# Attention steps regrouped: the context of tile t beside the scores of tile t+1, then both halves of the output product of tile t-1

## The chip, the cores and the metric

The kernel runs on one core of a Trainium2 chip. The metric is the device time of one execution in microseconds (us), as the median of several runs. The core has the engines PE (TensorE, matrix products), DVE (VectorE), ACT (ScalarE), POOL (GpSimd) and SP (SyncE, which here only issues transfers), each with an instruction queue of its own that is worked off in order. The engines wait for each other through semaphores.

## The reference

One layer of attention over single tokens with random features, and one layer of a feed-forward network on the half of the tokens that a router picks, each between a layer norm and a residual with a second norm. Input `x` is 4096 tokens of width 1024; there are 16 query heads and 8 key/value heads of 64.

```python
q, k = rope(h @ Wq.T + bq), rope(h @ Wk.T + bk)      # h = layernorm(x)
v = h @ Wv.T + bv
qp, kp = features(q), features(k)        # unit norm, product with R, then sin and cos
kv  = einsum('bhsf,bhsd->bsfd', kp, v)   # within each token, summed over the heads
out = einsum('bhsf,bsfd->bhsd', qp, kv)
x = x + layernorm(out.reshape(b, s, 1024) @ Wo.T + bo)
# then: router scores on layernorm(x), top half of the tokens,
# gelu(x_sel @ w1 + b1) @ w2 + b2, scattered back, layernorm, residual
```

## The kernel before

`attention_phase` first makes the projections and the features (16 sweeps of 8 slots each), which it parks in device memory. Its second part, which the change touches, runs over 32 tiles of 128 tokens (`tiles`), with `t` the step. A tile's work is:

- **laying out** (`lay_out(t)`, line 1075, ACT): the keys `m_kraw` of the tile are copied into `m_kf`;
- **scores** (`scores_of(t)`, line 1217, PE): small 64x64 products of keys `m_kf` and queries `m_qf` into `m_att_ps`, of which there is one buffer;
- **mask** (`mask(t)`, line 889, DVE): `m_att_ps` times `m_own` into `m_att`, of which there are two;
- **context** (`context_of(t)`, line 1232, PE): small 64x64 products of `m_att` and the values `m_vg` into `m_ctx_ps`, one buffer;
- **split** (`context_high`, line 1063, ACT, then `context_low`, line 895, DVE): `m_ctx_ps` into the pair `m_ctx_hi`, `m_ctx_lo`, two buffers;
- **output** (`output(t, h)`, line 1262, PE): for each half h of the width, 24 products of 128x512 into `m_y_ps`;
- **bias and norm** (`add_bias`, lines 907 to 916, DVE; `scale_of`, lines 738 to 744, POOL; `normalise`, line 1057, ACT; `residual`, line 756, POOL), then **route** (`route`, lines 926 to 930, DVE) and the store of the finished rows (`store_x1`, line 637, SP).

Call S(t) the scores, C(t) the context, and O(t,0), O(t,1) the halves of the output. PE runs in step t: S(t), O(t-1,0), C(t), O(t-1,1). The order is written out by hand for every engine, and nothing else sorts the instructions.

SP's program, which the change leaves as it is, sets when inputs come. In its iteration t it issues `load_k(t + 2)`, then `store_x1(t - 2)`, which waits for `residual(t - 2)`, then, behind that wait, `load_block(t // 4 + 1, PARTS[t % 4])`, then the load of rows of x for the residual. A block is what four tiles share: the queries `m_qf` and values `m_vg` of 512 tokens, loaded in four parts of two transfers each (lines 603 and 604), two buffers of each. With `PARTS = ((0,), (1,), (2, 3), ())` the last two parts of block b are issued in iteration 4b-2. S(4b) waits for all eight transfers:

```python
if t % TILES == 0:
    pe.wait_ge(block_in[bk % 2], 16 * BLOCK_DMAS * (bk // 2 + 1))
pe.wait_ge(k_laid, t + 1)
```

In steps 1 to 4 the last feature slots of the first part run beside (`tail_at`: lines 732 on POOL, 842 and 844 on DVE, 1036 on ACT), and in steps 26 to 31 the router's search over three quarters of the tokens (`sure_route`): per step two `settle`/`candidates` pairs on DVE and two counts on PE (line 141). After step 31 the feed-forward phase follows, which starts when the last tile's scores are out.

Of the kernel before, what the change touches and what calls it, by code (L numbers as in the profile page):

```python
# [224 lines left out]
def attention_phase(nc, x, w_qkv_t, b_qk, identity, head_sums, cos_t, sin_t, features, phase, v_bias, w_o_t, own_token, o_bias,  # L225
# [16 lines left out]
    ALL = 2 * SWEEP  # L242
# [12 lines left out]
    tiles = tokens // P  # L255
    SUB = GROUP // 2
    SUBS = GROUP // SUB
# [17 lines left out]
    with ExitStack() as ctx:  # L275
# [506 lines left out]
        def _(dve):  # L782
# [98 lines left out]
            def mask(t):  # L881
                dve.wait_ge(att_done, t + 1)
                if t >= 2:
                    dve.wait_ge(ctx_done, t - 1)
                for r in range(2):
                    src = att_ps[r][:].rearrange("p (nh t a) -> p nh t a", t=PAIRS, a=2)
                    dst = att[t % 2][:, :, :, :, r::2].rearrange("p a t n h -> p (n h) t a")
                    mine = own[:].rearrange("p (t a) -> p t a", a=2).unsqueeze(1).to_broadcast([P, PER_TILE * Q_TILES, PAIRS, 2])
                    last = nc.vector.tensor_tensor(dst, src, mine, ALU.mult)
                last.then_inc(masked, 1)  # L890

            def context_low(t, c):
                rows = slice(c * HEAD, (c + 1) * HEAD)
                dve.wait_ge(ctx_hi_done, SUBS * t + c + 1)
                nc.vector.scalar_tensor_tensor(out=ctx_lo[t % 2][:, rows, :], in0=ctx_ps[c][:].rearrange("p (n x) -> p x n", n=PER_TILE),
                                               scalar=feature_scale, in1=ctx_hi[t % 2][:, rows, :].bitcast(F32),
                                               op0=ALU.mult, op1=ALU.subtract).then_inc(ctx_lo_done, 1)
# [35 lines left out]
            def finish_score(t):  # L933
                at = tile_at(t)
                dve.wait_ge(scale_step, 2 * t + 2)
                dve.wait_ge(scored, t + 1)
                nc.vector.tensor_scalar(scales[:, at, 1:2], moments2[:, at, 0:1], scales[:, at, 0:1], -1.0, ALU.mult, ALU.mult)
                nc.vector.tensor_scalar(scores[:, at:at + 1], raw_scores[:, at:at + 1], scales[:, at, 0:1], br[:], ALU.mult,
                                        ALU.add).then_inc(final, 1)
# [12 lines left out]
                    mask(0)  # L952
            late_slots()
            for t in range(1, tiles + 2):
                if 1 < t < tiles:
                    mask(t)
                r = 2 * (t - FIRST_ROUND)
                if 0 < r <= Router.ROUNDS:
                    sure_route.settle(dve, r - 1, route_count)
                if 0 <= r < Router.ROUNDS:  # L960
                    sure_route.candidates(dve, r)
                if t == TIES:
                    sure_route.ties(dve)
                if t == LISTING:
                    sure_route.places(dve, route_rank)
                    sure_route.hot(dve, 0)
                if t <= tiles:
                    add_bias(t - 1, 0)
                if t < tiles:
                    for c in range(SUBS):  # L970
                        context_low(t, c)
                if 0 <= r < Router.ROUNDS:
                    sure_route.settle(dve, r, route_count)
                    sure_route.candidates(dve, r + 1)
                if t >= 2:
                    route(t - 2)
                if t == TIES:
                    sure_route.choose(dve, route_rank, route_over)
                if t <= tiles:
                    add_bias(t - 1, 1)  # L980
                if t >= 2:
                    finish_score(t - 2)
                if t == SURE_TILES + 1:
                    dve.wait_ge(final, SURE_TILES)
                    sure_route.keys(dve, scores[:, SURE_AT:tiles])
                if t == LISTING:
                    sure_route.write_list(dve, route_list, chosen[:, 0:sure // P], chosen_at[:, 0:sure // P], sure_listed,
                                          GROUP // 2, tiles)
                    nc.vector.memset(first_kept[:, 0:SURE_AT], 0.0)
                    nc.vector.tensor_copy(first_kept[:, SURE_AT:tiles], sure_route.sel[:])  # L990
                for g in tail_at(t):
                    slot(g)

        @block.scalar
        def _(act):
# [59 lines left out]
            def normalise(t):  # L1055
                act.wait_ge(y_rstd_step, 3 * t + 3)
                nc.scalar.activation(y[t % 2][:], y[t % 2][:], ACT.Identity, bias=y_shift, scale=y_rstd).then_inc(y_normed, 1)

            def context_high(t, c):
                act.wait_ge(ctx_done, t + 1)  # L1060
                if t >= 2:
                    act.wait_ge(y_done, HALVES * (t - 1))
                nc.scalar.activation(ctx_hi[t % 2][:, c * HEAD:(c + 1) * HEAD, :], ctx_ps[c][:].rearrange("p (n x) -> p x n", n=PER_TILE),
                                     ACT.Copy, scale=feature_scale).then_inc(ctx_hi_done, 1)

            def lay_out(t):
                act.wait_ge(k_in[t % 2], 32 * (t // 2 + 1))
                if t == 0:
                    for b in range(2):
                        act.wait_ge(v_stored[b], 16 * blocks * TILES // 2)  # L1070
                if t == 1:
                    act.wait_ge(mm_done, ALL)
                if t >= 2:
                    act.wait_ge(att_done, t - 1)
                nc.scalar.activation(kf[t % 2][:], kraw[t % 2][:].rearrange("p g (n t) -> p n t g", t=SUB), ACT.Copy).then_inc(k_laid, 1)
# [34 lines left out]
            for t in range(1, tiles + 2):  # L1110
                tail = tail_at(t)
                for g in tail[:1]:
                    slot(g)
                if t >= 2:
                    normalise(t - 2)
                if t + 1 < tiles:
                    lay_out(t + 1)
                if t < tiles:
                    for c in range(SUBS):
                        context_high(t, c)  # L1120
                for g in tail[1:]:
                    slot(g)

        @block.tensor
        def _(pe):
# [61 lines left out]
            def slot(g):  # L1187
                if g < ALL:
                    product(g)
                if g == TILES - 1:  # L1190
                    pe.wait_ge(consts_in, 16 * 5)
                if batch_at(g) is not None:
                    norms(batch_at(g))
                if g >= TILES - 1 and front_at(g) is not None:
                    transposes(front_at(g))
                for e in units_at(g):
                    unit(e)
                if g == FIRST_SCORES:
                    scores_of(0)
                if g == ALL - 1:  # L1200
                    context_of(0)

            def scores_of(t):

                bk, first = t // TILES, t % TILES * P
                if t:
                    pe.wait_ge(masked, t)
# [3 lines that stand above are left out]
                for n in range(PER_TILE):  # L1211
                    for c in range(SUBS):
                        m = SUBS * n + c
                        tok = slice(first + m * SUB, first + (m + 1) * SUB)
                        for r in range(2):
                            half = slice(r * HEAD, (r + 1) * HEAD)
                            last = nc.tensor.matmul(att_ps[r][c * HEAD:(c + 1) * HEAD, n * HEAD:(n + 1) * HEAD],
                                                    kf[t % 2][half, m, :, :], qf[bk % 2][half, :, tok], start=True, stop=True)
                last.then_inc(att_done, 1)
# [47 lines left out]
            for g in range(ALL):  # L1267
                slot(g)
            slot(ALL)
            for t in range(1, tiles + 1):  # L1270
                if t < tiles:
                    scores_of(t)
                if t == 1:
                    slot(ALL + 1)
                output(t - 1, 0)
                if t < tiles:
                    context_of(t)
                output(t - 1, 1)
                if t == LISTING:
                    sure_route.list_part(pe, 0, route_list)  # L1280
# [702 lines left out]
```

## Time and profile before

| | us |
|---|---|
| median of 3 runs | 2855.82 |
| lowest, highest | 2855.62, 2856.27 |
| the profiled execution | 2858.37 |
| its span in the trace | 2856.6 |
| mean granted TensorE clock | 0.984 of full speed |

Times below are of the profiled execution, from its span's start. A row of the timeline gives start, duration, engine, line and operation, then output and inputs by tile, how many instructions are merged, and in brackets how long the engine had been idle and who released it. PE rows with 64x64 are the small products; each shows twice the instructions of the code.

### The profile page before, as it was taken

What the parts mean: (1) busy time and instruction counts of PE and PEld (TensorE: products, weight loads), DVE (VectorE), ACT (ScalarE), POOL (GpSimd) and SP (SyncE); (2) the same over time, 40 slices, a digit from 0 to 9 for tenths busy, and PEclk for the clock granted to TensorE, in tenths of its full rate; (3) what the DMA queues carried; (4) which work ended last, traced back from release to release, by engine and by line L of the source; (5) the groups of instructions that cost most, each with busy time, mean ns of one, the idle gap of its engine ahead of it and who ended that gap; (6) DMA issues with size and microseconds to landing.
All of it is one profiled execution on the core that took longest, in us unless ns stands there. A gap on an engine that the chain in (4) does not pass through costs nothing.

```text
span 2856.6 us, 41087 instructions
## 1 busy us (share of the span) xinstructions
PE 2753.9 (96%) x15924; PEld 2170.4 (76%) x15924; DVE 1652.6 (58%) x2443; ACT 803.3 (28%) x1046; POOL 409.5 (14%) x463
## 2 busy tenths in 40 slices
PE   7999999999998899999599999999999999999997
PEld 6777777666665788887478878888887888888885
DVE  6777666777777666679444544444463444434444
ACT  2322233334345333332422212122142122122112
POOL 0111110112111443433400010000021000000003
PEclk9999999999999999999799999999999999999998
DMA  6565433455565877783511121111144111111112
GB/s 212 173 214 175 162 104 97 148 172 168 158 190 155 206 184 167 180 181 89 182 53 52 45 81 46 51 51 44 44 126 140 49 49 49 44 51 51 44 45 59
DMA packets 216211, 320.90 MB, mean 112 GB/s; under 512 B 50624, under 2 KB 116800, under 8 KB 216064
## 3 DMA queue, kind: packets, MB, share of 16 engines
q1 hardware_dynamic: 202928, 281.64, 34.0%
q0 software_dynamic: 7952, 27.81, 3.4%
q10 hardware_dynamic: 5184, 9.44, 1.1%
q8 instruction: 99, 1.62, 0.3%
q14 instruction: 48, 0.39, 0.1%
HBM read 234.51 MB, written 84.31 MB: 112 GB/s over the span
## 4 chain that ended last, share of the span: by engine, by line
PE 25%; issue 23%; POOL 1%; ACT 1%; DMA 1%; DVE 0%; SPq 0%; POOLq 0%; ACTq 0%
PE f_h_ps L1849 13%; PE f_o_ps L1871 12%; DMA out_x<-f_acc,chosen 0%; PE f_h_ps L1810 0%; POOL out_x L1497 0%; POOL out_x L1543 0%; ACT f_xt_hi L1723 0%; DMA f_raw<-in_w 0%; POOL f_var_eps L1475 0%; POOL f_rows L1484 0%; POOL f_rstd L1479 0%; ACT f_acc L1687 0%; ACT f_act_out L1714 0%; PE f_o_ps L1810 0%; PE f_o_ps L203 0%
## 5 line engine op out<-in xcount | busy, mean ns | idle before, releaser
L1588 DVE TENSOR_TENSOR f_acc<-f_o_ps,f_acc 128x512 f32<-128x512 f32 x512 | 345.9, 689 | 231.9 <-PE f_o_ps L1871 231.2
L1871 PE MATMUL f_o_ps<-f_w_hi,f_h_hi 128*128 128x512 f32 x1024 | 401.2, 392 | 11.9 <-DVE f_acc L1588 10.1
L1849 PE MATMUL f_h_ps<-f_xt_hi,f_w_hi 128*128 128x512 f32 x1024 | 401.5, 392 | 3.6 <-DVE f_xt_lo L1599 3.6
L1871 PE MATMUL f_o_ps<-f_w_lo,f_h_hi 128*128 128x512 f32 x1024 | 400.1, 391 | 0.0
L1871 PE MATMUL f_o_ps<-f_w_hi,f_h_lo 128*128 128x512 f32 x1024 | 400.1, 391 | 0.0
L1849 PE MATMUL f_h_ps<-f_xt_hi,f_w_lo 128*128 128x512 f32 x1024 | 399.0, 390 | 0.0
L1849 PE MATMUL f_h_ps<-f_xt_lo,f_w_hi 128*128 128x512 f32 x1024 | 399.0, 390 | 0.0
L1705 ACT ACTIVATE f_w_hi<-f_raw 128x1024 fp32r<-128x1024 f32 x128 | 135.2, 1056 | 880.6 <-DMA f_raw<-in_w 874.2
L827 DVE SCALAR_TENSOR_TENSOR p_stacked<-p_mm,p_bias,p_cs 64x512 f32<-64x512 f32 x384 | 287.7, 749 | 129.5 <-ACT p_squares L1022 53.4
L1576 DVE TENSOR_TENSOR f_w_lo<-f_raw,f_w_hi 128x1024 fp32r<-128x1024 f32 x128 | 156.3, 1221 | 334.4 <-ACT f_w_hi L1705 334.4
L1871 PEld LDWEIGHTS f_o_ps<-f_w_hi,f_h_hi 128*128 128x128 f32 x1024 | 193.3, 189 | 54.1 <-DVE f_acc L1588 11.4
L1849 PEld LDWEIGHTS f_h_ps<-f_xt_hi,f_w_hi 128*128 128x128 f32 x1024 | 192.7, 188 | 43.6 <-DVE f_xt_lo L1599 4.4
L1871 PEld LDWEIGHTS f_o_ps<-f_w_hi,f_h_lo 128*128 128x128 f32 x1024 | 193.2, 189 | 40.6
L1871 PEld LDWEIGHTS f_o_ps<-f_w_lo,f_h_hi 128*128 128x128 f32 x1024 | 193.4, 189 | 39.9
L1849 PEld LDWEIGHTS f_h_ps<-f_xt_hi,f_w_lo 128*128 128x128 f32 x1024 | 192.5, 188 | 40.5
L1849 PEld LDWEIGHTS f_h_ps<-f_xt_lo,f_w_hi 128*128 128x128 f32 x1024 | 192.7, 188 | 39.1
L1581 DVE TENSOR_TENSOR f_h_lo<-f_act_out,f_h_hi 128x512 fp32r<-128x512 f32 x128 | 88.6, 692 | 223.5 <-ACT f_h_hi L1717 222.6
L1165 PE MATMUL p_mm<-p_h_hi,region_a_hi 128*128 128x512 f32 x512 | 206.0, 402 | 0.0
L1165 PE MATMUL p_mm<-p_h_hi,region_a_lo 128*128 128x512 f32 x512 | 202.2, 395 | 0.0
L1165 PE MATMUL p_mm<-p_h_lo,region_a_hi 128*128 128x512 f32 x512 | 202.2, 395 | 0.0
L732 POOL TENSOR_TENSOR p_stage<-p_stage,p_spread 128x512 f32<-128x512 f32 x96 | 126.6, 1335 | 444.7 <-DMA p_spread<-norm_scratch 400.3
L1475 POOL TENSOR_SCALAR f_var_eps<-f_moments 128x1 f32<-128x1 f32 x16 | 7.7, 480 | 1058.2 <-DVE f_moments L1571 1057.6
(242 smaller groups left out, 4344.6 us busy)
## 6 DMA issues: line engine op xcount, KB each, us to landing
f_raw<-in_w SPq DMA_DIRECT2D x128, 512.0 KB, 3.6
p_spread<-norm_scratch SPq DMA_DIRECT2D x192, 128.0 KB, 3.9
feat_scratch<-p_stage SPq DMA_DIRECT2D x96, 256.0 KB, 3.0
p_xt<-in_x SPq DMA_DIRECT2D x32, 512.0 KB, 4.0
m_kraw<-feat_scratch SPq DMA_DIRECT2D x64, 256.0 KB, 7.4
m_qf<-feat_scratch SPq DMA_DIRECT2D x32, 512.0 KB, 5.5
m_xr<-in_x SPq DMA_DIRECT2D x32, 512.0 KB, 7.9
out_x<-m_xr SPq DMA_DIRECT2D x32, 512.0 KB, 4.5
```

What stands on the lines that cost most here:

```text
L732: nc.gpsimd.tensor_tensor(stage[stage_of(e)][:], stage[stage_of(e)][:], spread[e % SPREADS][:], ALU.mult).then_inc(scaled, 1)
L827: last = nc.vector.scalar_tensor_tensor(out=stacked[n % STACKS][j][c * HEAD:(c + 1) * HEAD, :], in0=mm[g % MM_BANKS][rows, :], scalar=bias ...
L1165: last = nc.tensor.matmul(bank[:], a, b, start=(k == 0 and t == 0), stop=(k == KT - 1 and t == 2))
L1475: nc.gpsimd.tensor_scalar(var_eps[:], moments[b][:, 1:2], LN_EPS, None, ALU.add).then_inc(scaled, 1)
L1576: nc.vector.tensor_tensor(lo, src, hi.bitcast(F32), ALU.subtract).then_inc(piece_l, 1)
L1581: nc.vector.tensor_tensor(h_lo[q % 2][:, f, :], act_out[f][:], h_hi[q % 2][:, f, :].bitcast(F32), ALU.subtract).then_inc(h_l, 1)
L1588: nc.vector.tensor_tensor(acc[at], o_ps[j % O_BANKS][:], acc[at], ALU.add).then_inc(added, 1)
L1705: nc.scalar.activation(hi, src, ACT.Copy).then_inc(piece_h, 1)
L1849: last = nc.tensor.matmul(h_ps[b][f][:], a, w, start=(k == 0 and t == 0), stop=(k == KT - 1 and t == 2))
L1871: last = nc.tensor.matmul(o_ps[j % O_BANKS][:], a, b, start=(f == 0 and t == 0), stop=(f == FT - 1 and t == 2))
```

## The change

PE's order in a step becomes C(t), S(t+1), O(t-1,0), O(t-1,1). S(1) and the last feature slot go ahead of the loop, and step 1 runs O(0,0), C(1), S(2), O(0,1). DVE takes `context_low(t)` and `mask(t+1)` at the head of its iteration (in iteration 1 behind the first `add_bias`). ACT takes `context_high(t)` first, then `normalise(t-2)` and `lay_out(t+2)`, a tile further on than before. The programs of SP and POOL are unchanged, and no instruction is added or removed.

```diff
@@ DVE
             for t in range(1, tiles + 2):
-                if 1 < t < tiles:
-                    mask(t)
+                def parts_and_mask():
+                    if t < tiles:
+                        for c in range(SUBS):
+                            context_low(t, c)
+                    if t + 1 < tiles:
+                        mask(t + 1)
+                if t > 1:
+                    parts_and_mask()
...
                 if t <= tiles:
                     add_bias(t - 1, 0)
-                if t < tiles:
-                    for c in range(SUBS):
-                        context_low(t, c)
+                if t == 1:
+                    parts_and_mask()
@@ ACT
-                if t >= 2:
-                    normalise(t - 2)
-                if t + 1 < tiles:
-                    lay_out(t + 1)
+                if t == 1:
+                    lay_out(2)
                 if t < tiles:
                     for c in range(SUBS):
                         context_high(t, c)
+                if t >= 2:
+                    normalise(t - 2)
+                if t + 2 < tiles:
+                    lay_out(t + 2)
@@ PE
             slot(ALL)
+            scores_of(1)
+            slot(ALL + 1)
             for t in range(1, tiles + 1):
-                if t < tiles:
-                    scores_of(t)
                 if t == 1:
-                    slot(ALL + 1)
-                output(t - 1, 0)
+                    output(0, 0)
                 if t < tiles:
                     context_of(t)
+                if t + 1 < tiles:
+                    scores_of(t + 1)
+                if t > 1:
+                    output(t - 1, 0)
                 output(t - 1, 1)
```

PE in step 7, up to the first scores of block 2, before:

```order
L1217 MATMUL m_att_ps<-m_qf,m_kf 64x64 [waits m_k_laid,m_masked]
L1217 MATMUL m_att_ps<-m_qf,m_kf 64x64 x31
L1262 MATMUL m_y_ps<-region_a_hi,m_ctx_hi 128x512 [waits m_y_added,m_ctx_lo_done]
...
L1232 MATMUL m_ctx_ps<-m_att,m_vg 64x64 [waits m_ctx_lo_done,m_masked]
L1232 MATMUL m_ctx_ps<-m_att,m_vg 64x64 x31
L1262 MATMUL m_y_ps<-region_b_hi,m_ctx_hi 128x512 [waits m_y_added,m_ctx_lo_done]
...
L1217 MATMUL m_att_ps<-m_qf,m_kf 64x64 [waits m_k_laid,m_block_in0,m_masked]
```

PE in step 7 after (the scores are line 1224, the context line 1239, the output line 1269 there):

```order
L1239 MATMUL m_ctx_ps<-m_att,m_vg 64x64 [waits m_ctx_lo_done,m_masked]
L1239 MATMUL m_ctx_ps<-m_att,m_vg 64x64 x31
L1224 MATMUL m_att_ps<-m_qf,m_kf 64x64 [waits m_k_laid,m_block_in0,m_masked]
L1224 MATMUL m_att_ps<-m_qf,m_kf 64x64 x31
L1269 MATMUL m_y_ps<-region_a_hi,m_ctx_hi 128x512 [waits m_y_added,m_ctx_lo_done]
...
L1269 MATMUL m_y_ps<-region_b_hi,m_ctx_hi 128x512 [waits m_y_added,m_ctx_lo_done]
```

S(8), with its wait for the whole of block 2 (`m_block_in0`), has moved from the head of step 8 into step 7, ahead of O(6,0) and O(6,1); it stands directly behind C(7).

ACT in steps 6 and 7, before (line 1057 is `normalise`, 1075 `lay_out`, 1063 `context_high`):

```order
L1057 ACTIVATE m_y0<-m_y0,m_y_small 128x1024 [waits m_y_rstd_step]
L1075 ACTIVATE m_kf1<-m_kraw1 128x1024 [waits m_att_done,m_k_in1]
L1063 ACTIVATE m_ctx_hi0<-m_ctx_ps0 128x512 [waits m_y_done,m_ctx_done]
L1063 ACTIVATE m_ctx_hi0<-m_ctx_ps1 128x512 [waits m_y_done,m_ctx_done]
L1057 ACTIVATE m_y1<-m_y1,m_y_small 128x1024 [waits m_y_rstd_step]
```

and after (1062, 1080 and 1068):

```order
L1068 ACTIVATE m_ctx_hi0<-m_ctx_ps0 128x512 [waits m_y_done,m_ctx_done]
L1068 ACTIVATE m_ctx_hi0<-m_ctx_ps1 128x512 [waits m_y_done,m_ctx_done]
L1062 ACTIVATE m_y0<-m_y0,m_y_small 128x1024 [waits m_y_rstd_step]
L1080 ACTIVATE m_kf0<-m_kraw0 128x1024 [waits m_att_done,m_k_in0]
L1068 ACTIVATE m_ctx_hi1<-m_ctx_ps0 128x512 [waits m_y_done,m_ctx_done]
```

The split now leads each step on ACT, and beside `m_ctx_hi0` it is the other buffer of keys, `m_kf0`, that is laid out: the tile after the next.

## Rows read from the trace of the kernel before

**Rows 1.** The page, part 1: busy time of each engine.
```profile
PE 2753.9 (96%) x15924; PEld 2170.4 (76%) x15924; DVE 1652.6 (58%) x2443; ACT 803.3 (28%) x1046; POOL 409.5 (14%) x463
```
**Rows 2.** Windows: length, busy PE, PEld, DVE, ACT, POOL, granted clock, DMA share, GB/s.
```profile
995.20:1267.00 271.80, 271.80 (x3521) 218.18 (x3520) 183.47 (x320) 86.23 (x80) 106.90 (x120) 1.00 0.79 177
1267.00:1339.20 72.20, 71.13 (x905) 57.13 (x904) 69.61 (x146) 21.21 (x20) 25.84 (x29) 1.00 0.57 132
```
**Rows 3.** Timeline, PE: the end of a half, C(17), the next half, S(18).
```profile
1151.19 0.40 PE L1262 MATMUL m_y_ps<-region_a_hi,m_ctx_lo 128*128 128x512 f32 x1
1151.52 1.16 PE L1232 MATMUL m_ctx_ps<-m_att,m_vg 64*64 64x64 f32 x64
1152.61 0.50 PE L1262 MATMUL m_y_ps<-region_b_hi,m_ctx_hi 128*128 128x512 f32 x1
1152.95 0.39 PE L1262 MATMUL m_y_ps<-region_b_lo,m_ctx_hi 128*128 128x512 f32 x1
...
1153.18 0.39 PE L1262 MATMUL m_y_ps<-region_b_hi,m_ctx_lo 128*128 128x512 f32 x1
...
1158.31 1.16 PE L1217 MATMUL m_att_ps<-m_qf,m_kf 64*64 64x64 f32 x64
```
**Rows 4.** Timeline, other engines in step 18, up to the keys' load.
```profile
1161.45 1.25 ACT L1057 ACTIVATE m_y<-m_y,m_y_small 128x1024 f32<-128x1024 f32 x1 [7.61 <-POOL m_y_small L744]
...
1162.78 2.41 POOL L756 TENSOR_TENSOR m_xr<-m_xr,m_y 128x1024 f32<-128x1024 f32 x1 [1.36 <-ACT m_y L1057]
...
1165.21 0.57 SPq L637 DMA_DIRECT2D out_x<-m_xr  x1
...
1169.21 0.47 SPq L604 DMA_DIRECT2D m_vg<-v_scratch  x1
...
1172.02 1.28 SPq L617 DMA_DIRECT2D m_kraw<-feat_scratch  x2
```
**Rows 5.** Landing of the last `m_vg` transfer of blocks 2, 3, 4 (and 5), 6, 7.
```profile
DMA to landing us min/median/max: 8.3/8.3/8.3
...
DMA to landing us min/median/max: 7.7/7.7/7.7
...
DMA to landing us min/median/max: 7.2/7.2/7.2
...
DMA to landing us min/median/max: 8.5/8.5/8.5
...
DMA to landing us min/median/max: 7.1/7.1/7.1
```
**Rows 6.** Timeline, PE: first work behind its waits in steps 1 to 5.
```profile
921.14 0.76 PE L1262 MATMUL m_y_ps<-region_b_hi,m_ctx_hi 128*128 128x512 f32 x1 [3.99 <-ACT p_stage L1032]
...
929.52 1.16 PE L1217 MATMUL m_att_ps<-m_qf,m_kf 64*64 64x64 f32 x64
...
952.49 1.16 PE L1232 MATMUL m_ctx_ps<-m_att,m_vg 64*64 64x64 f32 x64 [2.49 <-DVE m_att L889]
...
972.18 1.99 PE L1232 MATMUL m_ctx_ps<-m_att,m_vg 64*64 64x64 f32 x64 [6.02 <-DVE m_att L889]
...
981.68 1.16 PE L1217 MATMUL m_att_ps<-m_qf,m_kf 64*64 64x64 f32 x64
```
**Rows 7.** Windows behind those waits, columns as in rows 2.
```profile
920.00:921.10 1.10, 0.00 (x0) 0.00 (x0) 1.10 (x1) 1.10 (x3) 0.00 (x0) 0.57 0.64 238
...
950.10:952.40 2.30, 0.00 (x0) 0.00 (x0) 2.30 (x4) 1.77 (x3) 0.00 (x0) 1.00 1.19 285
```
**Rows 8.** Timeline: keys laid out for tile 2, block 1's last transfer.
```profile
920.89 1.98 ACT L1075 ACTIVATE m_kf<-m_kraw 128x1024 f32<-128x1024 f32 x1
...
946.69 0.47 SPq L604 DMA_DIRECT2D m_vg<-v_scratch  x1
```
**Rows 9.** Landing of all transfers of `m_kraw`.
```profile
DMA to landing us min/median/max: 3.7/7.4/9.5
```
**Rows 10.** Instruction groups by line, steps 6 to 25: the mask.
```profile
L889 DVE TENSOR_TENSOR m_att<-m_att_ps,m_own 128x512 f32<-128x512 f32 x40 | 40.3, 1092 | 0.1
```

## The prediction

> **What bounds the kernel now.** The busy times come first: PE 96%, DVE 58%, everything else less [rows 1]. The attention steps lie between 929 and 1369 us. Taken by stage, PE has no idle time at all at full clock in steps 6 to 25, where DVE works 183 of 272 us [rows 2]; in the router's steps 26 to 30 DVE is busy 69.6 of 72.2 us and PE loses a little. So PE is the bound, and the next question is what its time consists of. The closest view of PE shows it [rows 3]: large products start 0.23 us apart (1152.95, 1153.18), but around a small group the starts are 0.33 us (large to first small), 1.09 us (small group to first large) and 0.34 us (to the second large). Together 1.76 us, where two plain distances would be 0.46: a small group costs 1.30 us of PE. A half step is 24 large products and a small group, 1158.31 - 1151.52 = 6.79 us, a step 13.58 us. That is "busy" time in the records, yet part of it is the change from one shape of product to the other.
>
> **Part 1, small groups side by side.** Both groups of a step are followed by one change of shape instead of two. The 64 small records last 1.16 us in all, and one of them lasts 0.22, so they stream in about 0.94 us; the weight loads, read in the same way, give 0.90. The second of two adjacent groups should therefore add 0.90 to 0.96 us instead of 1.30: 0.34 to 0.40 saved, I take 0.38. A step becomes 13.20 us. From step 5 to step 30 there are 26 such pairs: 26 x 0.38 = **-9.9 us** (-8.8 to -10.4). All of it is on PE and so on the path. Step 31 has one small group less, since all scores have moved a step forward: **-1.3 us**, the 1.3 that step 1 has more, which is counted there.
>
> **Part 2, what S(t+1) now waits for.** The scores have moved ahead by 12 us and more, their inputs have not. Three kinds of input:
>
> The mask: DVE's iteration t now starts with `context_low(t)` and `mask(t+1)`. The mask is two instructions of 1.09 us [rows 10] behind S(t+1) and the split; with S(t+1) done 2.1 us into the step and the split about 1.4 us later it is ready at some 5.6 us, and C(t+1) asks for it at 13.2. Covered by over 7 us.
>
> The keys: `lay_out(t+2)` stands in ACT's iteration t. SP issues its load in the worst case 1172.02 - 1158.31 = 13.7 us after the start of the step before [rows 4], 0.5 us into step t, and it lands within 9.5 us [rows 9]; ACT's copy (2.0 us, [rows 8]) is done at 12 us, and S(t+2) comes at 14.3. Nothing, with 2 us of room.
>
> The block: here is no cover. Take E for the moment at which O(t-3,1) is done and step t = 4b-2 starts, 1158.31 for b = 5. First the bias on DVE, the scale on POOL, `normalise` (E+3.1), `residual` (E+4.5) and only then SP's `store_x1` at E+6.9, behind which the last two parts of the block are issued, the last one at E+10.9 [rows 4]. It takes 8.3, 7.7, 7.2, 7.2, 8.5 and 7.1 us to land for blocks 2 to 7 [rows 5] (7.2 twice); the six last issues lie between E+10.6 and E+11.0, and the landings are at E+19.2, 18.3, 18.2, 18.1, 19.4 and 18.0. Before, S(4b) came at E+27.2, so 8 us and more of this was hidden by step 4b-1. After, C(4b-1) starts at E+13.2 and S(4b) directly behind it, at E+14.25, or E+14.5 in the router's step. The chain up to SP doesn't get shorter: on ACT `context_high(t)` now goes ahead of `normalise`, but it ends at E+2.3, before the scale is there at E+3.1. The six waits are 4.9, 4.0, 3.9, 3.8, 5.1 and 3.5 us: **+25.2 us**. Behind S(4b) in PE's queue stand both halves of O(4b-2), and so everything. If landings are as short as the shortest of these (7.1) or as long as the longest (8.5), each wait is 3.7 or 5.1, in sum 22 to 31.
>
> **Part 3, the clock.** While PE waits, its clock can fall. It did in two waits of these steps [rows 6, 7]: after 3.99 us the clock was at 1.2 GHz (0.57 over the last 1.1 us of the wait), and the 24 products took 929.52 - 921.14 = 8.38 us instead of 5.5, 2.9 lost; after 6.02 us C(4) and O(3,1) took 9.50 instead of 6.79, 2.7 lost. Over a wait of 2.49 us it stayed at 1.00, 2.4 GHz, and C(3) took 1.16 us, where C(4), behind the long wait, took 1.99. The new waits are 3.5 to 5.1 us, nearer to the one of 3.99: I take a fall in all six, at 2.8 each: **+16.8 us** (0 to +17). The Trainium skill ("TensorE: Matmul & The Clock Gate", the section on HAM oscillation) says that a transfer waited for once per pass of a loop brings the clock down in every pass; it would charge all six too, and the wait of 2.49 us is the one row here that held.
>
> **Part 4, steps 1 to 4.** These are irregular. S(2) now stands between C(1) and O(0,1) and needs `lay_out(2)`, which ACT ends at 920.89 + 1.98 = 922.87 [rows 8]; O(0,1) had started at 921.14. Step 2 so starts 1.7 + about 1.2 us late, at 932.4 instead of 929.52, and step 3 at 945.6. The last transfer of block 1 was issued at 946.69 [rows 8], shifts by the same 2.9 us to 949.6 and lands some 7.6 us later, 957.2: S(4), due at 946.7, waits over 10 us. Then 12.1 us of the step and 2.8 for the clock: step 4 starts at 972.1 and step 5 at 985.3, against 981.68 before: **+3.6 us**. The waits for the mask in steps 3 and 4 (2.49 and 6.02 us) go away, since the mask no longer stands behind `route`, but the wait for the block takes their place.
>
> **Part 5, the router's steps.** The second window of rows 2 runs from S(26) to S(31) and is 72.2 us long; five plain steps are 67.9, and eight counts, each taken as one more place of 0.23 us, 1.8. Of the 2.5 us left over the rank products of step 30 need a few tenths, the rest is waiting for DVE, whose order is looser afterwards: **-2.2 us** (0 to -4, with the end of step 31).
>
> **Sum:** -9.9 - 1.3 + 25.2 + 16.8 + 3.6 - 2.2 = +32.2 us. The feed-forward phase moves as a whole. The profiled execution (span 2856.6, time 2858.37) becomes 2890.6; it lies 2.55 over the median, so the median 2855.82 becomes **2888 us**.
>
> **Rivals.**
> *The clock holds* in the new waits, all or most: 3.5 us lies between 2.49, where it held, and 3.99, where it fell. 2888 - 16.8 = 2871. For it speaks that four of six waits are 4.0 us or less.
> *The block is there in time*, and the change is faster. It decides at one point: the last `m_vg` has to land by E+14.25, under 3.4 us after its issue at E+10.9. Then parts 2 and 3 vanish and 2855.8 - 9.9 - 1.3 + 3.6 - 2.2 = 2846. Against it: none of the six took less than 7.1, behind other transfers in the same queue. The Trainium skill ("DMA: Bandwidth & Descriptors", the anatomy of one DMA, gpsimd path) fits 2.0 us plus bytes at 436 GB/s, an estimate of 2.6 us for these 256 KB, and by that no wait would be left; the rows here are on SP's queue and show three times as much.
> *The groups don't merge*: PE may empty itself between C(t) and S(t+1) too, as they read other tiles and write other banks. No row shows two small groups in succession. Then part 1 is 0 and the time 2898.
> *A further wait*: the keys have 2 us of room where SP's queue is longest. If `lay_out` comes 4 us later than I have it, S waits 2 us in the seven steps behind a block's last transfers, 14 us more, 2902.
>
> **How the numbers follow.** Forecast as summed 0.62; clock holds 0.15; block in time 0.07; no merging 0.08; a further wait 0.05; some balance of these near the old time 0.03. The range 2866 to 2900 takes in the forecast with its bounds (waits 22 to 31 us, some clock falls missing), the held clock and the case without merging: 0.85, and leaves out the rest. What a measurement tells from no change is about 0.2%, 5.7 us. Faster 0.07, the same 0.03, slower 0.90.
>
> **What would show it.** In the trace after: PE rows of the scores of tiles 8, 12, 16, 20, 24 and 28 with 3.5 to 5 us of idle time, and 10 at tile 4; the granted clock at half behind them, and the rest of that step near 15 us instead of 12.1; undisturbed steps of 13.2 us, and 2.2 us from a C(t) to the first large product. Undisturbed steps of 13.58 would mean that nothing merges. No idle time at those tiles would mean that I misread the load's place in SP's queue or its landing, and the forecast falls with it.

## The result: slower, and the profile after

The changed kernel takes 2882.58 us, the median of 4 runs (2881.59 to 2884.30); the kernel before, beside it, 2855.72 (2854.66 to 2856.27). The ratio is 1.0095, with a 95% interval of 1.0082 to 1.0107: 26.9 us slower, where 32.2 were forecast.

The busy times of the page hardly move against [rows 1], and PE has even 1.5 us less of it. PE's waits are idle time, and what the fallen clock adds to its busy time the pairs take off again, so the busy table can't show where the new time is.

```profile
span 2879.8 us, 41088 instructions
...
PE 2752.4 (96%) x15924; PEld 2176.3 (76%) x15924; DVE 1644.9 (57%) x2443; ACT 805.8 (28%) x1046; POOL 411.2 (14%) x463
```

The view of the waits of PE from step 5 to the end of the attention shows it. Columns: engine, what it computes, its line, what released it, us in total, times, longest.

```profile
PE m_att_ps L1224 <- issue: 24.2, 6, 6.1
```

Six waits at the scores (the only other one in these steps is of 0.6 us). Before there was none in the first window of [rows 2]. "issue" means that no compute engine released PE. The timeline shows what did. Here are PE and SP's queue around the opening of block 2 (step 6 starts with C(6) at 992.11, the E of the prediction):

```profile
992.11 1.16 PE L1239 MATMUL m_ctx_ps<-m_att,m_vg 64*64 64x64 f32 x64
...
993.10 1.11 PE L1224 MATMUL m_att_ps<-m_qf,m_kf 64*64 64x64 f32 x64
...
994.14 0.51 PE L1269 MATMUL m_y_ps<-region_a_hi,m_ctx_hi 128*128 128x512 f32 x1
...
999.01 0.57 SPq L637 DMA_DIRECT2D out_x<-m_xr  x1
...
1003.00 0.47 SPq L604 DMA_DIRECT2D m_vg<-v_scratch  x1
...
1005.35 1.16 PE L1239 MATMUL m_ctx_ps<-m_att,m_vg 64*64 64x64 f32 x64
...
1010.18 1.16 PE L1224 MATMUL m_att_ps<-m_qf,m_kf 64*64 64x64 f32 x64 [3.67 <-issue]
...
1024.22 1.16 PE L1239 MATMUL m_ctx_ps<-m_att,m_vg 64*64 64x64 f32 x64
```

How long the last transfer of the block took to land, alone, for tile 8 and for tile 12:

```profile
DMA to landing us min/median/max: 7.1/7.1/7.1
...
DMA to landing us min/median/max: 9.5/9.5/9.5
```

The store of x1 comes at E+6.9 and the block's last transfer at E+10.9, both as in [rows 4]; it lands 7.1 us later, at 1010.1, and S(8) starts at 1010.18. It is the same at every opening: for tiles 8 to 28 the last transfer is issued between E+10.8 and E+10.9, takes 7.1, 9.5, 6.8, 7.7, 7.1 and 6.9 us, and S(4b) starts 0.05 to 0.13 us behind its landing. At tile 4 too it starts 0.12 us behind it. The Trainium skill ("DMA: Bandwidth & Descriptors", the anatomy of one DMA, gpsimd path) gives an estimate of 2.6 us for a transfer of this size; this trace doesn't agree, it shows 7.1 on SP's queue, as [rows 5] did.

The undisturbed step reads off the same rows: C(6) to C(7) is 13.24 us, S(7) starts 0.99 behind C(6), and the first large product follows at 994.14, 2.03 behind C(6). The groups merge.

The other block openings, and tile 4:

```profile
950.66 1.99 PE L1224 MATMUL m_att_ps<-m_qf,m_kf 64*64 64x64 f32 x64 [8.69 <-issue]
...
1071.10 1.99 PE L1224 MATMUL m_att_ps<-m_qf,m_kf 64*64 64x64 f32 x64 [6.06 <-issue]
...
1130.86 1.98 PE L1224 MATMUL m_att_ps<-m_qf,m_kf 64*64 64x64 f32 x64 [3.29 <-issue]
...
1189.70 1.98 PE L1224 MATMUL m_att_ps<-m_qf,m_kf 64*64 64x64 f32 x64 [4.26 <-issue]
...
1249.14 1.16 PE L1224 MATMUL m_att_ps<-m_qf,m_kf 64*64 64x64 f32 x64 [3.63 <-issue]
...
1307.34 1.26 PE L1224 MATMUL m_att_ps<-m_qf,m_kf 64*64 64x64 f32 x64 [3.27 <-issue]
```

The clock fell at each of them, but not each time in the same way. Windows over the wait at tile 8 and what follows it, columns as in rows 2:

```profile
1008.50:1010.10 1.60, 0.00 (x0) 0.00 (x0) 0.08 (x1) 1.23 (x1) 0.29 (x1) 1.00 1.07 241
1010.10:1012.00 1.90, 1.82 (x66) 1.69 (x67) 0.60 (x1) 0.00 (x0) 1.90 (x1) 0.82 1.16 161
1012.00:1014.00 2.00, 2.00 (x7) 1.54 (x6) 1.37 (x2) 0.00 (x0) 0.18 (x1) 0.50 0.97 188
1014.00:1016.00 2.00, 2.00 (x9) 1.64 (x8) 0.00 (x0) 1.42 (x1) 0.00 (x0) 0.82 0.95 227
```

At tile 8 the clock is full to the end of the wait, goes to half (0.50) only after the scores have run, and comes back within the next 4 us. The scores' own length tells the two kinds apart: 1.16 us (1.26 at tile 28) where the fall came later, 1.98 or 1.99 where the group itself ran at 1.2 GHz.

**Where the 26.9 us are.** Counted from the first context product (896.46 before, 892.70 after) and then from the start of step 5 to the start of step 31 (S in the kernel before, C in the one after):

| stretch or term | forecast | measured |
|---|---|---|
| start of step 5 (85.22 us before, 86.19 after) | +3.6 | +1.0 |
| 26 pairs of groups, 13.59 to 13.22 us a step | -9.9 | -9.5 |
| six delays of S(4b), each from 0.98 behind C(4b-1) | +25.2 | +25.25 |
| rest of these six steps over an undisturbed one (clock) | +16.8 | +11.6 |
| a stall in steps 13 and 14 | none | +1.1 |
| router's steps up to step 31 | -2.2 | -1.4 |
| step 31 to the end | -1.3 | -1.05 |
| sum | +32.2 | +27.0 |

An undisturbed step is 13.22 us, and 13.69 where it is step 27 with the router's counts (so long it is in the runs below in which nothing waits there). The steps 5 to 31 last 357.55 us before and 384.59 after, +27.04, which the five middle terms fill. The stall is one that the prediction had no term for: in step 13 PE stands still for 0.6 us between two products of one half at full clock, and steps 13 and 14 take 14.12 and 13.39 us. The two profiled spans differ by only 23.2, since the phase ahead of the attention was 3.8 us shorter in the second one. Its length varies from run to run (the first context product comes between 891.4 and 896.5 us in the traces of this case), so that the sum of the table meets the 26.9 of the medians to 0.1 is partly luck.

### The profile page after: what moved, and what is told of

Its sections match the earlier page's. It is cut to its first block, busy times and chain, and to the rows that moved or that the text cites. A ratio compares the mean times of both kernels' runs of the same rounds, so it can differ in the third digit from the quotient of the medians.

```text
span 2879.8 us, 41088 instructions
## 1 busy us (share of the span) xinstructions
PE 2752.4 (96%) x15924; PEld 2176.3 (76%) x15924; DVE 1644.9 (57%) x2443; ACT 805.8 (28%) x1046; POOL 411.2 (14%) x463
## 3 DMA queue, kind: packets, MB, share of 16 engines
q8 instruction: 99, 1.62, 0.3%
## 4 chain that ended last, share of the span: by engine, by line
PE 25%; issue 23%; POOL 1%; ACT 1%; DMA 1%; DVE 0%; SPq 0%; POOLq 0%; ACTq 0%
PE f_h_ps L1859 12%; PE f_o_ps L1881 12%; DMA out_x<-f_acc,chosen 0%; PE f_h_ps L1820 0%; DMA f_raw<-in_w 0%; POOL out_x L1507 0%; POOL out_x L1553 0%; ACT f_xt_hi L1733 0%; POOL f_rows L1494 0%; POOL f_var_eps L1485 0%; POOL f_rstd L1489 0%; ACT f_acc L1697 0%; ACT f_act_out L1724 0%; PE f_o_ps L1820 0%; ACT f_h_hi L1727 0%
## 5 line engine op out<-in xcount | busy, mean ns | idle before, releaser
L1881 PE MATMUL f_o_ps<-f_w_hi,f_h_hi 128*128 128x512 f32 x1024 | 401.0, 392 | 12.3 <-DVE f_acc L1598 10.7
L1715 ACT ACTIVATE f_w_hi<-f_raw 128x1024 fp32r<-128x1024 f32 x128 | 135.3, 1057 | 882.0 <-DMA f_raw<-in_w 876.3
```

The source lines that it names most:

```text
L1715: nc.scalar.activation(hi, src, ACT.Copy).then_inc(piece_h, 1)
L1881: last = nc.tensor.matmul(o_ps[j % O_BANKS][:], a, b, start=(f == 0 and t == 0), stop=(f == FT - 1 and t == 2))
```

## The experiments

In the expectations "the changed kernel" is the one after. No run leaves anything out of the computation; the one with the filler adds products that nobody reads.

**Is it the block, and only the block?** The same kernel, with the block's four parts asked for in the first two of the four steps:

```diff
-    PARTS = ((0,), (1,), (2, 3), ())
+    PARTS = ((0, 1), (2, 3), (), ())
```

> The changed kernel with one line altered: the parts of the next block are loaded in SP's iterations 4b-4 and 4b-3 of a block (two parts in each) instead of 4b-4, 4b-3 and 4b-2. If S(4b) waits for the block's last transfers (my theory), all the waits at tiles 8 to 28 go, 25.2 us in the trace after, and with them the clock's 11.6 us, and most of the 10 us and more at tile 4: 2882.6 - 36.8 = 2846, and down to 2835 with tile 4. If the wait before S(4b) is for something else that comes once in four steps (the keys or the mask), the time stays within 5 us of 2882.6. If the earlier burst of transfers delays the keys, waits of ACT's layout appear at the tiles behind it and the time stays above 2850.

Measured: 2843.35 us (2839.11 to 2846.81), ratio to the kernel before 0.995 [0.9933, 0.9967]. The scores of tiles 8 to 28 now start directly behind their context product and the change becomes a gain. So they had waited for the block and for nothing else. But two waits of another kind appear, for the keys of tiles 6 and 7, where more transfers are under way:

```profile
973.06 1.16 PE L1224 MATMUL m_att_ps<-m_qf,m_kf 64*64 64x64 f32 x64 [1.13 <-ACT m_kf L1080]
...
992.40 1.99 PE L1224 MATMUL m_att_ps<-m_qf,m_kf 64*64 64x64 f32 x64 [5.88 <-ACT m_kf L1080]
```

This was the rival of a further wait. It doesn't show in the changed kernel, yet the room of 2 us given to the keys there is small enough that another order of loads uses it up.

A third interruption, of 1.26 us, is neither for the block nor for the keys: it lies inside S(12), behind 59 of its 64 records.

```profile
1062.62 0.34 PE L1224 MATMUL m_att_ps<-m_qf,m_kf 64*64 64x64 f32 x5 [1.26 <-issue]
```

It is of the kind of the stall in step 13. Ten such stalls, of 0.3 to 1.3 us each, stand between 960 and 1380 us in seven of the traces, and each ends 2.4 to 3.0 us behind the start of a packet of the instruction queue q8, which in the changed kernel moves one every 11 us or so (35 between 990 and 1370 us). That PE waited for its program there fits, and wasn't tried apart.

The same edit in the kernel before:

> The kernel before with the same earlier loads as in the run before. There S(4b) came 8 us after the block had landed, so no wait can go: 2855.7, within 3 us. If the earlier loads are worth something by themselves (or harm the keys or the store of finished rows), it moves by more than that, and the gain of the earlier loads in the changed order must be read less this.

Measured: 2852.80 us (10 runs, 2844.72 to 2854.97), ratio 0.9985 [0.9975, 0.9994]: 3 us less. The early block alone isn't the gain of the run above.

**What does the clock cost?** Cheap products into unused columns fill the wait, so PE stays busy while the data come no sooner:

```diff
                     context_of(t)
+                if (t + 1) % TILES == 0 and t < 27:
+                    for _ in range(18):
+                        nc.tensor.matmul(route_ps[:, P:4 * P], wo_hi[0][:, 0, 0:P], wo_hi[0][:, 1, 0:3 * P], start=True, stop=True)
                 if t + 1 < tiles:
```

> The changed kernel with 18 further products of 128x384 (about 3 us at full clock) into unused columns of a bank between C(4b-1) and S(4b), for the tiles 4 to 24: PE works through most of its wait, and waits for the same transfers. It measures the clock's share alone. If the clock's fall costs what I read from the trace after (1.8, 2.3, 1.5, 2.7, 1.6 us at tiles 8 to 24, about 2 at tile 4), the waits stay and 8 to 12 us go: 2871 to 2875. If the time behind the waits is lost to something else (products held by other engines), nothing changes, 2882; if the fillers outlast the waits, it is slower than 2882.6.

Measured: 2872.36 us (2870.93 to 2874.08), ratio 1.0057 [1.0041, 1.0074], so 10.2 us less than the changed kernel. The same transfers are waited for, only with a busy engine (at tile 8 the delay is 3.60 us where it was 3.85):

```profile
1006.62 1.16 PE L1239 MATMUL m_ctx_ps<-m_att,m_vg 64*64 64x64 f32 x64
1007.71 3.42 PE L1286 MATMUL m_route_ps<-region_a_hi 128*128 128x384 f32 x18
1011.20 1.16 PE L1224 MATMUL m_att_ps<-m_qf,m_kf 64*64 64x64 f32 x64
```

The filled openings are tiles 4 to 24, six of them; tile 28 isn't filled. In the changed kernel the clock costs 1.80, 2.33, 1.52, 2.72 and 1.62 us at tiles 8 to 24, 10.0 in sum. With the filler, what these five steps take beyond 13.22 us and their delay is 0.3 us in sum: that is the clock's share, gone. Tile 4 still waits 5.14 us behind its filler and keeps 1.4 of its 2.8. The 10.2 us of the medians aren't this alone. In the trace the five delays are 2.6 us shorter as well and the stall of steps 13 and 14 is missing, and against that the unfilled tile 28, whose last transfer took 9.8 us to land, costs 4.2 us more. These happen to cancel in good part, so the price is better read from the steps than from the medians.

**Does the price follow the queue?** The block later still, behind the loads of x:

```diff
-                if t < tiles - TILES:
-                    load_block(t // TILES + 1, PARTS[t % TILES])
...
                 if 3 <= t and t - 3 + XR < tiles:
                     load_x(t - 3 + XR)
+                if t < tiles - TILES:
+                    load_block(t // TILES + 1, PARTS[t % TILES])
```

> The changed kernel, with load_block moved behind the loads of rows of x in SP's iteration: the same bytes, the last transfer of a block issued and landed some 2 to 2.5 us later. If S(4b) waits for exactly that landing, each of the seven waits grows by it: 2882.6 + 14 to 17 = 2898, with waits of 5.5 to 6.5 us in the trace at tiles 8 to 28. If something else ended those waits too, less than 5 us.

Measured: 2899.07 us (2897.58 to 2900.13), ratio 1.0155 [1.0138, 1.0172]. The waits at tiles 8 to 28 are 4.66, 7.18, 5.09, 6.60, 5.83 and 5.88 us, 35.2 in sum instead of 24.2. The time came out as expected, 16.5 us more, the waits only in part: they grow by 1.0 to 2.6 us, 13.0 with tile 4, and S(4b) again starts 0.06 to 0.14 us behind the landing each time. The last transfer is issued only 0.4 to 1.2 us later, between E+11.3 and E+12.0; the rest is that it takes longer, 8.8 to 9.5 us to its landing. Another 2.7 us in the trace are steps 6 and 14, each with a stall inside the scores. The block's last transfer for tile 8 now stands behind `out_x` and `m_xr`:

```profile
1003.74 0.57 SPq L637 DMA_DIRECT2D out_x<-m_xr  x1
1004.42 0.56 SPq L628 DMA_DIRECT2D m_xr<-in_x  x1
...
1008.11 0.48 SPq L604 DMA_DIRECT2D m_vg<-v_scratch  x1
```

**And the other way?** The block ahead of the store of x1, whose wait for the residual was what held SP up to E+6.9:

```diff
-                if t >= 2:
-                    store_x1(t - 2)
                 if t < tiles - TILES:
                     load_block(t // TILES + 1, PARTS[t % TILES])
+                if t >= 2:
+                    store_x1(t - 2)
```

> The changed kernel with one pair of lines exchanged in SP's iteration: load_block before store_x1, so that the block's transfers no longer stand behind a store that waits for the end of tile t-2's chain. My theory says that what costs is the place behind that wait (E+6.9): the last transfer is then issued before E+3 and landed by E+11, ahead of S(4b) at E+14.25. All waits at tiles 4 to 28 go, 25.2 + 11.6 and some 10 at tile 4, and as the loads stay spread over three steps, the keys' waits of the run with two parts in each step (1.1, 5.9 and 1.3 us there) go as well: 2836, a few us below that run's 2843. If instead the amount loaded in so few steps is what is too much, it is no better than that run.

Measured: 2836.80 us (2834.53 to 2841.35), ratio 0.9939 [0.9919, 0.9958], as expected to a microsecond. The last transfer is now issued between E+1.7 and E+2.3 for tiles 12 to 28 and lands by E+10.0, where S(4b) comes at E+14.2; for tile 8 it is E+6.3 and E+13.0, just in time. From step 5 on neither block nor keys are waited for, and only a stall of 0.71 us inside S(12) is left (the 1.3 us that the expectation counts among the keys' waits of the first run were such a stall too). In steps 1 to 4 two waits are left:

```profile
921.22 1.99 PE L1224 MATMUL m_att_ps<-m_qf,m_kf 64*64 64x64 f32 x64 [9.45 <-ACT m_kf L1080]
...
946.80 1.16 PE L1224 MATMUL m_att_ps<-m_qf,m_kf 64*64 64x64 f32 x64 [1.77 <-issue]
```

Together these three runs move one thing, the place of the block's transfers in SP's queue, and the time goes 2899, 2883, 2837. The place behind the store is what was expensive: it kept the block waiting for a residual it doesn't need.

**Only the scores of a new block later.** Here S(4b) stands between the two halves, at these tiles alone:

```diff
+                if (t + 1) % TILES == 0:
+                    output(t - 1, 0)
                 if t + 1 < tiles:
                     scores_of(t + 1)
-                if t > 1:
+                if t > 1 and (t + 1) % TILES:
                     output(t - 1, 0)
```

> The changed kernel, with S(4b) between O(4b-2,0) and O(4b-2,1) again for the eight tiles that open a block; everywhere else C and S stay side by side, and loads are as in the changed kernel. S(4b) then comes 5.5 us later, at E+19.9, where E is the start of step 4b-2; the landings are at E+18.0 to 19.4. My theory: the waits at tiles 8 to 28 go but for tenths, and 5.5 of the 8.7 us at tile 4; 7 pairs less side by side cost 0.38 us each: 2882.6 - 25.2 - 11.6 - 5 + 3 = 2844. If the wait belongs to the keys or the mask (one buffer later in ACT's and DVE's order), S meets it in both places and the time stays above 2860.

Measured: 2849.17 us (7 runs, 2843.60 to 2852.06), ratio 0.9974 [0.9962, 0.9985], 5 us over the expectation. The waits for the block are gone at tiles 8 to 28, and 1.46 us are left at tile 4. But the keys of tiles 6 and 7 now come late, by 1.39 and 2.28 us, the second time with the clock down (the wait for those of tile 2, 7.06 us here, was there before):

```profile
991.89 1.99 PE L1224 MATMUL m_att_ps<-m_qf,m_kf 64*64 64x64 f32 x64 [2.28 <-ACT m_kf L1080]
```

The expectation had costed the block alone; as soon as it no longer sets the pace, the keys and the router's counts (two waits, 2.8 us) do. Steps 5, 6 and 27 take 8.1 us more than undisturbed ones.

**The keys of tile 2.** The wait of 9.45 us is the longest left. This kernel is the one of 2836.8 with `lay_out(2)` moved ahead on ACT, before the last weight pieces:

```diff
                 root(batch_at(ALL))
+                lay_out(2)
                 for i in pieces_at(ALL + 1):
...
-                if t == 1:
-                    lay_out(2)
```

> The run with load_block before store_x1, and lay_out(2) moved on ACT to a place where it sat idle for 3 us, ahead of the last weight pieces, so that S(2) needn't wait 9 us behind C(1). O(0,1) behind S(2) waits for the last feature drain in any case, some 8 us after C(1); so of the 9.15 us only S(2)'s own time and 2 us more are to be had: 3 to 4 us less than the run with the exchange alone, about 2832. If step 1 is held by the drain and the weights alone, it is the same within 1 us.

Measured: 2836.28 us (2834.35 to 2841.74), ratio 0.9942 [0.9924, 0.9961]. The 3 to 4 us aren't there. The step itself did what it should: S(2) starts at 909.81, directly behind C(1), and C(1) to C(2) shrinks from 20.05 to 16.71 us. Two steps on it is given back:

```profile
943.36 1.99 PE L1223 MATMUL m_att_ps<-m_qf,m_kf 64*64 64x64 f32 x64 [3.44 <-issue]
```

PE reaches S(4) earlier and waits longer for block 1, 3.44 instead of 1.77 us, and now the clock falls. C(3) to C(4) takes 18.32 instead of 15.22 us: 3.3 won, 3.1 lost. The wait for the keys had hidden the block.

**What is the pair of groups worth?** S(t+1) between the halves in steps 2 to 25, everything else as in the first experiment:

```diff
+                if 1 < t < 26:
+                    output(t - 1, 0)
                 if t + 1 < tiles:
                     scores_of(t + 1)
-                if t > 1:
+                if t >= 26:
                     output(t - 1, 0)
```

> The run with early blocks (two parts in each of two iterations, 2843.35), with S(t+1) between O(t-1,0) and O(t-1,1) in steps 2 to 25, so that no two small groups stand side by side there. It prices the first part of my sum alone: 24 pairs at 0.38 us each, 9.1 us slower, 2852.5 (8.2 to 9.6), and steps of 13.6 us in place of 13.22. It could come out a little better where the keys were late, as S comes 5.5 us later in the step. If the gain is not from the change of shape, it stays at 2843.

Measured: 2842.17 us (2840.11 to 2842.98), ratio 0.9957 [0.9941, 0.9974], against 2843.35: no difference, where 9 us were expected. The step does change by what was expected, 13.60 against 13.22:

```profile
991.58 1.16 PE L1224 MATMUL m_att_ps<-m_qf,m_kf 64*64 64x64 f32 x64 [1.28 <-ACT m_kf L1080]
...
998.38 1.16 PE L1239 MATMUL m_ctx_ps<-m_att,m_vg 64*64 64x64 f32 x64
...
1005.18 1.16 PE L1224 MATMUL m_att_ps<-m_qf,m_kf 64*64 64x64 f32 x64
```

But S(7), half a step later, waits 1.28 us for the keys and not 5.88, and the clock stays up. From C(5) to C(25) side by side takes 275.19 us and apart 273.35: the pairs win 7.6, and the late keys, the clock and the stall in S(12) lose 9.4. To price the pair without late keys, the same was done on the kernel of 2836.8, together with the order of loads alone in the kernel before:

> The changed kernel with the block's transfers issued ahead of the store of x1, and with S(t+1) moved behind O(t-1,0) in steps 2 to 25, so that in these steps the two small groups stand apart as in the kernel before. It prices the pairing where neither the block nor the keys are late. Theory (a pair saves 0.38 us, as steps of 13.22 against 13.60 us show): 24 pairs x 0.38 = 9.1 us more than with the groups side by side under the same order of loads (2836.8), so about 2846; the wait of 1.8 us at tile 4 goes as well, which takes up to 2 off: 2844 to 2846. Rival (what the side-by-side groups win on PE is lost elsewhere, and the gain of that run over the kernel before came from the looser order of DVE or of the first steps alone): the same 2837, within 2 us. Undisturbed steps 13.60 either way.

> The unchanged kernel with only the order of SP's queue changed: the parts of the block are issued ahead of the store of x1, as in the changed kernel of 2836.8 us. Theory: its PE has no wait for the block in tiles 8 to 28, so nothing is won there; only the irregular steps 1 to 4 may shift: 2855.7, within 4 us. Rival (the order of the loads by itself carries the gain of that run): about 2840 or less.

Measured: 2840.53 us (2839.15 to 2843.49), ratio 0.9951 [0.9939, 0.9963], for the groups apart, and 2847.56 us (9 runs, 2846.06 to 2850.39), 0.9973 [0.9964, 0.9983], for the kernel before with the new order of loads. Both expectations missed, the first one halfway between its theory and its rival, and the second between its own two.

Rows of the groups apart, and windows over 320 us of its steps:

```profile
919.89 1.98 PE L1224 MATMUL m_att_ps<-m_qf,m_kf 64*64 64x64 f32 x64 [7.43 <-ACT m_kf L1080]
...
928.83 1.16 PE L1239 MATMUL m_ctx_ps<-m_att,m_vg 64*64 64x64 f32 x64
...
969.59 1.16 PE L1239 MATMUL m_ctx_ps<-m_att,m_vg 64*64 64x64 f32 x64
```

```profile
940.00:1260.00 320.00, 320.00 (x4199) 257.10 (x4198) 216.81 (x398) 105.08 (x100) 128.99 (x146) 1.00 0.83 187
```

PE never stops there. From C(5) to C(25) it takes 1241.54 - 969.59 = 271.95 us; side by side it was 1238.26 - 972.31 = 265.95. The 6.0 us are 20 x 0.37 = 7.4, less 1.4 for the stall of 0.71 and the slower steps around it that only the pair has. In steps 1 to 4 it is the reverse: C(1) to C(5) takes 58.30 us apart and 61.71 side by side, since S(2) and S(4) ask for keys and block half a step sooner. Up to C(31) the pair is 3.8 us ahead in the traces, 3.7 in the medians. The two were not timed in one series and their intervals overlap, so the size of that rest is less certain than the 6.0 and the 3.4 that make it up.

The kernel before with the new order of loads says in part where the other 15 us of the best kernel come from. By medians 7.6 are the order of the loads alone. In its trace C(0) to C(5) is 87.15 us, where it was 988.48 - 896.46 = 92.02: 4.9 lie in steps 1 to 4, and steps 5 to 31 are unchanged (358.4 us from C(5) to C(31), 358.2 before). Where the other 2.7 lie stays open; the phases ahead and behind vary by that much and more from trace to trace. The next 7.0 (2847.56 to 2840.53, one series) come with the change's order of DVE and ACT and with contexts and scores half a step ahead of the outputs. C(25) to C(31) accounts for 86.65 - 82.74 = 3.9 of it, of which the 5 pairs of steps 26 to 30 are 1.8. Steps 1 to 4 account for some 5: C(0) to C(5) is 10.6 us shorter, 5.5 of which is half an output that now stands behind C(5). Behind C(31) 1.4 are lost again. The last 3.7 are the rest of the pairs.

## Why the prediction held, and where it was off

**The bound.** PE was the bound and stayed it; the time came in as idle time of PE and as busy time at half clock. Right.

**Part 1, the pairs.** 13.22 us a step for 13.20 forecast, 9.5 us for 9.9. The second group adds its streaming time and no change of shape. The rival that the groups don't merge is out, on the step of 13.24 us and on the 13.60 of the two kernels with the groups apart.

**Part 2, what S waits for.** The store came at E+6.9 and the last transfer at E+10.9 as in [rows 4]; the six delays are 3.85, 6.24, 3.47, 4.43, 3.81 and 3.45 us. The sum, 25.25, meets the 25.2 forecast more closely than the single ones do, and that is luck: the landing of 9.5 us at tile 12 was longer than any in [rows 5] and put its delay outside the bounds of 3.7 to 5.1, and 3.47 and 3.45 lie just under them. That the wait is for this landing is shown by three places of the block in the queue, and by each S(4b) starting within 0.13 us of it. The rival that the block is in time is out. The mask was covered, as forecast. The keys were covered too from step 5 on, but not by much: three other orders made them late.

**Part 3, the clock.** The mis-sized term. That it falls in all six was right, and the rival that it holds is out: even 3.27 us brought it down. The Trainium skill's section on HAM oscillation ("TensorE: Matmul & The Clock Gate"), a fall in every pass that waits for a transfer, agrees with the trace at each of the six openings, though at tiles 8, 24 and 28 the scores still ran at or near full clock. The price of 2.8 was taken from the two falls of [rows 6], behind which PE worked some 6 us at half clock each time. Here that stretch was about 3 us at tiles 8, 16, 24 and 28, and 5 and 6 at tiles 12 and 20, and the price 1.9 on average (1.5 to 2.7), 11.6 in sum instead of 16.8; with the filler 10.0 us of it became 0.3. The length of the wait doesn't set the price: with the block later, waits of 4.7 to 10.7 us cost 1.6 to 2.2. So one value from two rows stood for six falls, and the range "0 to 17" carried the miss, not the sum.

**Part 4, steps 1 to 4.** +1.0 for +3.6. Step 2 started 34.9 us behind C(0) where 35.9 was forecast, and S(4) was 8.87 us late where the working had 10.5. The clock's 2.8 at tile 4 was right. Here too is the one sum of a rival that doesn't hold: "the block is there in time" was priced at 2846 with the +3.6 left in, but most of this part was itself a wait for block 1. With the block ahead of the store C(5) comes 78.9 us behind C(0) and not 86.2, and the time is 2836.8.

**Part 5, the router's steps.** -1.4 for -2.2, the pairs counted apart. Steps 26, 28, 29 and 30 are as long as in the run with the block ahead of the store to 0.02 us (13.47, 13.69, 13.79 and 14.35 against 13.45, 13.69, 13.78 and 14.36), so what the looser DVE is worth there is had in the changed kernel too. Only step 27 holds the wait and the half clock; it is counted with the 13.69 of that run, which leaves 1.6 us for the clock, like at the other tiles with some 3 us at half clock.

**What no part had.** The stall in steps 13 and 14, +1.1.

Misses of -5.2 (the clock), -2.6 (steps 1 to 4), +1.1 (the stall) and +0.8 us (the router's steps) make most of the difference between 2888 and 2882.6. The direction hung on part 2 alone: 14 us of cover asked from a queue that needs 18.

## What to carry to other kernels

Moving a consumer ahead moves its deadline, and its producers have deadlines of their own: before such a change, read for each input when it lands against when it will be asked for, and look at what stands ahead of its issue in the queue. Here a store that waits for a late result stood ahead of a load that needs nothing; two lines exchanged make the change 19 us faster than the kernel before (2836.8, ratio 0.9939), where alone it is 27 us slower. Of the 19, about 8 are had by the two lines without the change (2847.56). And a wait removed in front of another wait can be worth nothing, as the 3.3 us won and 3.1 lost at tile 2 and 4 show: count it only to the next input's landing.

## What the runs showed of the hardware

The length of a wait alone doesn't say whether the clock falls. 1.28 and 1.77 us held, and 2.49 in [rows 6]; but 2.28 us fell, with PE behind it at half clock:

```profile
991.89:993.90 2.01, 2.00 (x65) 1.89 (x65) 1.69 (x6) 1.23 (x3) 1.05 (x3) 0.50 1.05 318
993.90:996.00 2.10, 2.10 (x7) 1.68 (x8) 2.00 (x2) 0.84 (x1) 1.17 (x1) 0.68 1.10 254
```

And the fall can come after the work has resumed, as at tile 8, where 64 scores still ran in 1.16 us. The price then was 1.8 us, against 2.3 and 2.7 where the clock was down already at the end of the wait (tiles 12 and 20); but tile 16, at half clock from the start, cost only 1.5. The price goes with the time that PE then works at half clock, some 3 us at tiles 8 and 16, 5 and 6 at tiles 12 and 20. What decides how long that is these runs don't tell.
